# A language-model tower on one core: layer inputs turned by crossbar transfers, scores in 16-bit passes, staging in the list

## What was changed

The layer inputs `x.0`, `x.1` and the MoE input are split in halves while still token-major (`HRX`, `XNP`), and each half pair is turned by two transposing transfers on SyncE's queue. The scores take t in halves (`TT` becomes a pair, with a new VectorE step `t/D`) and run as three 16-bit passes, as does the router with split weights (`rwp`). Loads, splitting and stores of expert weights become rows of the list. The addition of epsilon ahead of each inverse root goes from VectorE to GpSimd.

```diff
-    row("x/P", .45, [("embed.0/D", "o3.0/G")[l]])
-    row("x/A", 1.25, ["x/P"], ["t/P", "v/P", "sc/P"])
-    row("x/D", .74, ["x/A"])
-    row("t/P", 1.35, ["x/D"])
+    row("x/A", .62, [("embed.0/D", "o3.0/G")[l]], ["x/S"])
+    row("x/D", 1.1, ["x/A"])
+    row("x/S", 3.0, ["x/D"], ["t/P", "v/P", "sc/P"])
+    row("t/P", 1.35, ["x/S"])
     row("t/A", .62, ["t/P"], ["sc/P"])
-    row("v/P", 1.35, ["x/D"])
+    row("t/D", .74, ["t/A"])
+    row("v/P", 1.35, ["x/S"])
...
-    row("sc/P", .95, ["t/A"])
+    row("sc/P", .68, ["t/D"])
...
-    row("mstat/D", 1.5, ["z/D"], ["m1/A"])
-    row("mroot/G", 1.4, ["mstat/D"])
+    row("mstat/D", 1.2, ["z/D"], ["m1/A"])
+    row("mroot/G", 1.8, ["mstat/D"])
...
-    row("mx/P", .45, ["fnorm/D"])
-    row("mx/A", 1.25, ["mx/P"], ["router/P", "keep_x/S"])
-    row("mx/D", .74, ["mx/A"])
-    row("keep_x/S", 2.5, ["mx/D"])
-    row("router/P", .95, ["mx/A"])
+    row("mh/A", .62, ["fnorm/D"], ["mt/S"])
+    row("ml/D", 1.1, ["mh/A"])
+    row("mt/S", 3.0, ["ml/D"], ["router/P", "keep_x/S"])
+    row("keep_x/S", 2.5, ["mt/S"])
+    row("router/P", .7, ["mt/S"])
...
 def stage_rows():
-    return [("stage/A", .55, [], [("stage/D", 4)]), ("stage/D", .62, ["stage/A"], [])]
+    rows = []
+    for k in range(3):
+        before = (f"st{k - 1}/D", 1) if k else ("st2/D", 2)
+        rows += [(f"sl{k}/S", .5, [], [before]), (f"arrive{k}/L", 3.0, [f"sl{k}/S"], []),
+                 (f"st{k}/A", .55, [f"arrive{k}/L"], [("keepw/S", 2)]), (f"st{k}/D", .62, [f"st{k}/A"], [])]
+    return rows + [("keepw/S", .5, ["st2/D"], [])]
...
+                def turn_h(g, l):
+                    if g:
+                        for name in ("t", "v", "sc"):
+                            sp.wait_ge(*filled(g - 1, f"{name}.{l}"))
+                    sp.wait_ge(xd_made[l], g + 1)
+                    for j in range(G):
+                        sp.dma_start(HTX[l][:, :, :, j * P:(j + 1) * P].rearrange("p a k t -> p (a k) t"),
+                                     HRX[l][:, j].rearrange("p a d -> p (a d)"), transpose=True).then_inc(hx_ready[l], 16)
...
-                for n in range(NSTAGE, 3 * NX):
-                    sp.wait_ge(stage_low, n - NSTAGE + 1)
-                    load_expert(sp, n)
-                    if n % 3 == 2:
-                        keep_weights(n // 3 - 1)
-                keep_weights(NX - 1)
                 clear(0)
...
-                            i = products(ps(g, n)[:, js], [(TT[l][:, k, js], HTF[l][:, k, js]) for k in range(KB)])
+                            i = products(ps(g, n)[:, js], [(ta[:, k, js], xa[:, k, js]) for k in range(KB)
+                                                           for ta, xa in passes(both(TT[l]), HX2[l])])
...
                     elif stem == "x":
-                        dve.wait_ge(*taken(g, n))
-                        dve.tensor_tensor(flat(HTX[l][:, 1]), flat(HTF[l]), flat(HTX[l][:, 0]), ALU.subtract).then_inc(hx_ready[l], 1)
+                        dve.wait_ge(xa_made[l], g + 1)
+                        dve.tensor_tensor(HRX[l][:, :, 1], H[l], HRX[l][:, :, 0], ALU.subtract).then_inc(xd_made[l], 1)
+                    elif stem == "t":
+                        dve.wait_ge(th_made[l], g + 1)
+                        release(g, n, dve.scalar_tensor_tensor(flat(TT[l][:, 1]), ps(g, n)[:], IWS, flat(TT[l][:, 0]), ALU.mult,
+                                                               ALU.subtract))
```

More of the change, by code:

```diff
@@ L215, in schedule @@
     end, todo = {}, dict.fromkeys(us, 0)
-    clock = dict.fromkeys("PADGS", 0.0)
+    clock = dict.fromkeys("PADGSL", 0.0)
     since, held, bank = [0.0] * banks, [False] * banks, {}
@@ L245, in turn_of @@
     def turn_of(at, g):
-        if at[:5] == "stage":
-            return 4.0 * g - 120.0
+        if at[:2] in ("sl", "st") and at[2] in "012" or at[:3] in ("arr", "kee") and at[4] in "wve":
+            return 12.0 * g - 120.0
         return 1e4 + g if at[0] == "e" and "." not in at else PACE * g - rest[at]
@@ L331, in build @@
         minus_half = sb("minus_half", [P, G])
+        floor_of = {at: sb(f"floor_{at}", [P, G]) for at in "monr"}
         zmax = sb("zmax", [P, G * HEADS])
@@ L403, in build @@
         EMB = tok(cut())
-        H, UM, HM, HR, UO, VO, HTF, TT, HTX, HTY, SM, PT, RT, AP = ([None] * NL for _ in range(14))
+        H, UM, HM, HR, UO, VO, HRX, TT, HTX, HTY, SM, PT, RT, AP = ([None] * NL for _ in range(14))
         for l in range(NL):
@@ L407, in build @@
             UM[l], HM[l], HR[l], UO[l], VO[l] = (tok(cut()) for _ in range(5))
-            HTF[l], TT[l] = (feat(cut()) for _ in range(2))
+            HRX[l] = cut().bitcast(F16).rearrange("p (j a d) -> p j a d", j=G, a=2)
+            TT[l] = pair(cut(), KB)
             HTX[l], HTY[l] = (pair(cut(), KB) for _ in range(2))
@@ L427, in build @@
         BT = cut(2).rearrange("p (a c t) -> p a c t", a=2, c=4)
-        PPT, XF = (feat(cut()) for _ in range(2))
+        PPT = feat(cut())
+        XNP = cut().bitcast(F16).rearrange("p (j a d) -> p j a d", j=G, a=2)
         O, TO, HO, XN = (tok(cut()) for _ in range(4))
@@ L474, in build @@
             [sem(f"{n}{l}") for l in range(NL)]
-            for n in ("x_low_ready", "y_high_ready", "probs_ready", "sums_inverted", "mid_normed", "mid_ready",
+            for n in ("x_turned", "y_high_ready", "probs_ready", "sums_inverted", "mid_normed", "mid_ready",
                       "residual_ready", "hidden_ready", "dn_quarter_done", "out_normed", "out_ready"))
+        xa_made = [sem(f"x_high_made{l}") for l in range(NL)]
+        xd_made = [sem(f"x_low_made{l}") for l in range(NL)]
+        th_made = [sem(f"t_high_made{l}") for l in range(NL)]
         xs_ready = sem("slot_normed")
@@ L479, in build @@
         qe_ready = [sem(f"{n}_tanh_ready") for n in "qk"]
-        fa_ready = [sem(f"f_abs_ready{j}") for j in range(G)]
+        fa_ready = sem("f_abs_ready")
         ve_ready = [sem(f"v_tanh_ready{j}") for j in range(G)]
@@ L528, in build @@
         yg_scaled = sem("y_weighed")
-        var_ready = {at: sem(f"variance_ready_{at}") for at in NORM}
+        var_ready = {at: sem(f"variance_ready_{at}") for at in NORM if at != "r"}
         rstd_ready = {at: sem(f"rstd_ready_{at}") for at in NORM}
@@ L532, in build @@
         pool_step = sem("pool_step")
-        ex_ready = [sem(f"early_rows_loaded{n}") for n in range(NHB)]
+        ex_ready = [sem(f"shared_rows_loaded{n}") for n in range(NHB)]
         et_ready = sem("early_tanh_ready")
@@ L584, in att_dst @@
             return Wao[:, a, k]
+        NSET = 4 * NL + 5
         steps = [0]
@@ L658, in _ @@
                 pool.memset(minus_half[:], -0.5)
+                pool.memset(floor_of["m"][:], EPS)
+                pool.memset(floor_of["o"][:], EPS)
+                pool.memset(floor_of["n"][:], EPS * EPS / (1.0 + EPS))
+                pool.memset(floor_of["r"][:], (2.0 * WS) ** 2 * EPS)
                 pool.memset(ones[:], 1.0)
@@ L752, in build @@
         GROUPS |= {at: NEARLY for at, _, _, _ in early_rows()} | {"ews/S": 1, "tab0/D": 1, "tab1/D": 1, "tab2/D": 1}
-        GROUPS |= {at: 3 * NX for at, _, _, _ in stage_rows()}
+        GROUPS |= {at: NX for at, _, _, _ in stage_rows()}
         ORDER, BANK = schedule(ROWS, GROUPS)
@@ L920, in gate_up @@
                         pe.wait_ge(ws_ready, 16 * NSH)
-                    pe.wait_ge(xpb_ready[g % NHB], 16 * (g // NHB + 1))
+                    pe.wait_ge(ex_ready[g % NHB], 32 * len(range(g % NHB, NEARLY, NHB)) + 16 * (g // NHB + 1))
                 if n >= 2:
@@ L1131, in keep_h, with turn_x @@
                     sp.dma_start(hd[g], flat(HO)).then_inc(ho_stored, 16)
+                def turn_x(g):
+                    if g:
+                        sp.wait_ge(*filled(g - 1, "rl"))
+                        sp.wait_ge(xp_stored, 16 * g)
+                    sp.wait_ge(xn_ready, 2 * g + 2)
+                    for j in range(G):
+                        sp.dma_start(XP[:, :, :, j * P:(j + 1) * P].rearrange("p a k t -> p (a k) t"),
+                                     XNP[:, j].rearrange("p a d -> p (a d)"), transpose=True).then_inc(xm_ready, 16)
+                def turn_h(g, l):
+                    if g:
+                        for name in ("t", "v", "sc"):
+                            sp.wait_ge(*filled(g - 1, f"{name}.{l}"))
+                    sp.wait_ge(xd_made[l], g + 1)
+                    for j in range(G):
+                        sp.dma_start(HTX[l][:, :, :, j * P:(j + 1) * P].rearrange("p a k t -> p (a k) t"),
+                                     HRX[l][:, j].rearrange("p a d -> p (a d)"), transpose=True).then_inc(hx_ready[l], 16)
                 def keep_x(g):
-                    sp.wait_ge(xm_ready, g + 1)
+                    sp.wait_ge(xm_ready, 16 * G * (g + 1))
                     sp.dma_start(xpd[g], XP.rearrange("p a k t -> p (a k t)")).then_inc(xp_stored, 16)
@@ L1141, in keep_weights @@
                 def keep_weights(e):
```

(90 more changed lines are left out.)

113 lines of the change are left out of this document (55 added, 58 removed).

## The computation

```python
h = emb[x] + pos[:Tx][None]
for l in range(2):
    residual = h
    q, k, v = h @ wq[l], h @ wk[l], h @ wv[l]
    wei = jnp.einsum('btd,bsd->bts', q, k) * inv_sqrt_d        # causal mask, softmax
    h = _layer_norm(residual + (attn @ v) @ wo[l], ga[l], ba[l])
    m = relu(h @ wup[l] + bup[l]) @ wdown[l] + bdown[l]
    h = _layer_norm(h + m, gm[l], bm[l])
h = h + slot_attention(_layernorm(h))      # q, k, v, f projections, scan, w_o
h = h + moe(_layernorm(h))                 # softmax(xf @ router_w), top 2 of 8 experts, shared part
```

## Baseline

| | |
|---|---|
| median of 3 runs | 2274.1 us (2268.11 to 2277.15) |
| the profiled execution | 2277.13 us, span 2275.4 us |
| PE / DVE / ACT / POOL busy | 95% / 76% / 65% / 54% |
| 100 to 110 us of the span | PE 6.68 us, DMA share 0.91, granted clock 0.64 |
| 110 to 120 us | PE 9.33 us, granted clock 1.00 |
| 800 to 1,200 us | PE 400.00, DVE 335.02, ACT 299.18, POOL 228.30 us, granted clock 1.00, DMA share 0.22 |
| 1,640 to 1,700 us | PE 54.64 us |
| 1,900 to 2,275 us | PE 356.79, DVE 254.60, DMA share 0.60 |

### One profiled run, no edit

One profiled execution on the slowest core, in us unless ns is written; L12 is line 12 of the kernel. 1 busy time (PEld: TensorE's weight loads), 2 busy tenths in 40 slices (PEclk: granted clock), 3 DMA queues, 4 the chain that ended last, 5 costly groups with the idle time before them and its releaser, 6 DMA issues.

```text
span 2275.4 us, 52285 instructions
## 1 busy us (share of the span) xinstructions
PE 2154.2 (95%) x18981; PEld 1897.5 (83%) x18981; DVE 1737.2 (76%) x4217; ACT 1487.4 (65%) x3347; POOL 1239.1 (54%) x1349
## 2 busy tenths in 40 slices
PE   3399999999999999999999999999897999999998
PEld 2289888888888888888888888888776888898887
DVE  3466788888888888888888888878887665665777
ACT  3467777777777777777677777676642455554555
POOL 0166555655555655555655555545322666664776
PEclk7599999999999999999999999999999999999999
DMA  5900011222111222111221111223343665744676
GB/s 181 306 15 11 6 53 62 71 73 97 61 66 61 75 84 80 66 62 65 72 103 61 66 62 69 75 86 124 110 158 135 204 182 165 252 126 117 209 223 189
DMA packets 135869, 243.73 MB, mean 107 GB/s; under 512 B 22848, under 2 KB 63744, under 8 KB 135616
## 3 DMA queue, kind: packets, MB, share of 16 engines
q1 hardware_dynamic: 98736, 157.87, 19.8%
q0 software_dynamic: 32400, 81.06, 12.1%
q10 hardware_dynamic: 4480, 1.46, 0.3%
HBM read 137.55 MB, written 138.15 MB: 121 GB/s over the span
## 4 chain that ended last, share of the span: by engine, by line
PE 81%; DVE 7%; DMA 4%; ACT 2%; issue 2%; POOL 1%; SPq 0%; DVEq 0%; ACTq 0%; POOLq 0%
PE bank L1184 36%; PE bank L1274 14%; PE bank L891 7%; PE bank L1212 5%; PE bank L1343 5%; PE bank L941 4%; PE bank L1320 3%; PE bank L1253 2%; DMA arena<-xs_by_expert,ridx 2%; PE bank L1300 1%; PE bank L900 1%; PE bank L1395 1%; ACT arena L975 1%; DVE arena L1023 1%; PE bank L1246 1%
## 5 line engine op out<-in xcount | busy, mean ns | idle before, releaser
L1492 ACT ACTIVATE arena<-bank,bupc 128x256 f32<-128x256 f32 (+1 forms) x1024 | 394.3, 503 | 129.4 <-PE bank L1184 127.7
L1274 PE MATMUL bank<-Wdn,arena 128*128 128x256 f16 x3072 | 372.4, 273 | 0.3 <-DVE arena L1750 0.3
L1184 PE MATMUL bank<-arena,Wup 128*128 128x256 f16 x3072 | 362.2, 273 | 2.0 <-DVE arena L1712 1.5
L1274 PEld LDWEIGHTS bank<-Wdn,arena 128*128 128x128 f16 x3072 | 296.4, 98 | 42.2 <-DVE arena L1750 0.5
L1184 PEld LDWEIGHTS bank<-arena,Wup 128*128 128x128 f16 x3072 | 300.5, 98 | 36.9 <-DVE arena L1712 1.7
L891 PE MATMUL bank<-arena 128*128 128x256 f16 x2760 | 321.6, 273 | 5.1 <-DMA arena<-x_pairs 4.1
L891 PEld LDWEIGHTS bank<-arena 128*128 128x128 f16 x2760 | 270.2, 98 | 38.2 <-DMA arena<-x_pairs 5.8
L1428 ACT ACTIVATE arena<-bank 128x512 f32<-128x512 f32 (+2 forms) x352 | 191.3, 563 | 146.7 <-PE bank L1184 136.3
L1750 DVE TENSOR_TENSOR arena<-arena 128x512 f16<-128x512 f32 x256 | 198.4, 787 | 71.3 <-ACT arena L1492 70.3
L1612 POOL TENSOR_TENSOR arena<-arena,gb 128x512 f32<-128x512 f32 x128 | 163.8, 1279 | 127.5 <-ACT arena L1435 124.8
L1606 POOL TENSOR_TENSOR rstd_m<-vare_m,minus_half 128x2 f32<-128x2 f32 x64 | 66.0, 1030 | 240.8 <-DVE vare_m L1700 240.3
(11 more groups left out here) (219 smaller groups left out, 4735.2 us busy)
## 6 DMA issues: line engine op xcount, KB each, us to landing
xs_by_expert<-zero SPq DMA_DIRECT2D x32, 2048.0 KB, 8.0
y_by_slot<-arena SPq DMA_DIRECT2D x71, 256.0 KB, 2.1
h_rows<-arena SPq DMA_DIRECT2D x32, 256.0 KB, 2.1
x_pairs<-arena SPq DMA_DIRECT2D x32, 256.0 KB, 2.0
arena<-x_pairs SPq DMA_DIRECT2D x32, 256.0 KB, 4.6
arena<-h_rows SPq DMA_DIRECT2D x32, 256.0 KB, 4.7
out<-arena SPq DMA_DIRECT2D x32, 256.0 KB, 2.8
expert_weights<-arena SPq DMA_DIRECT2D x10, 768.0 KB, 5.5
```

The lines of the kernel that those rows point to most:

```text
L1184: i = pe.matmul(dst, lhs, rhs, start=(n == 0), stop=(n == len(pairs) - 1))
L1274: i = pe.matmul(ps(g, n)[:, j * D:(j + 1) * D], xa[:, k, j * P:(j + 1) * P], wa[:, k], start=q + j + k + p == 0, stop=q == 3 and j == G - ...
L1492: i = act.activation(dst[:, m], ps(g, n)[:, m * GT:(m + 1) * GT], ACT.Relu, scale=IWS, bias=bupc[:, l, 2 * q + m:2 * q + m + 1])
```

## On the chip

Faster: a run takes 1.5% less time than it did.

The changed kernel took 2241.1 us (median of 4 runs, 2236.16 to 2243.7) where the kernel before took 2275.6 us beside it: ratio 0.9851, 95% interval 0.982 to 0.9882, a gain of about 34 us. The forecast was 2,224 us, 2,185 to 2,285.

The account below looks back on a forecast made before the run. The prediction took TensorE to bound the tower loop: 2274 us before, less 70 for work taken off it, plus 20 for turned inputs queued behind the clearing, start zero, gives 2,224 us, range 2,185 to 2,285.

Parts of the forecast that it names:

- loss of 0.6 us a group: Tower loop: turned inputs wait in SyncE's queue behind the 7.9 us clearing; mostly hidden, 0.6 us a group, 20 us given back.
- zero for the start: Start: staging as list steps may return some of VectorE's 22.4 us wait, but first turned inputs queue among loads; counted zero.
- TensorE sets the pace, and what leaves it shortens the loop: Tower loop: TensorE busy 400.0 of 400 us, about 48 us a group; work removed shortens the kernel unless a new wait appears.
- Scores save 0.66 us a group, the router perhaps 0.2: Tower loop: 16-bit passes cut one layer's scores from 0.98 to 0.65 us, 0.66 for two layers; router perhaps 0.2.
- The twelve transposes save 1.32 us: Tower loop: twelve float32 transposes a group (x of both layers, MoE input) leave TensorE, which a run of twelve holds 1.32 us.
- VectorE and GpSimd have room for their added steps: Tower loop: VectorE, at 84%, gains t's low half and a wider subtraction, GpSimd seven small adds; both have room.
- Gain and loss count in all 32 groups, 70 - 20 us: Tower loop, 110 to 1,640 us: about 2.2 us gained and 0.6 lost a group, over 32 groups 70 and 20 us.
- The end of the loop has no term of its own: End of loop: no separate gain or loss was forecast; the 635 us after the loop were to stay.
- slower by 4 us of standing in every group: Tower loop: turned inputs wait out the clearing, TensorE stands about 4 us a group, 128 us lost, 2,332 us; slower 0.15.

## Looking back

### Why the prediction was right in size, and where its steps failed

The kernel became faster because TensorE, which sets the pace of the tower loop, was given less to do: 2.4 us a group by the timeline, of which 1.58 us reached the period (48.33 to 46.75 us), 32.3 us over groups 0 to 23. The largest part of the measured 34 us is scores and router in 16-bit passes: the kernel before with these alone took 2249.6 us beside 2276.2. The listed staging with the additions moved to GpSimd, not measured apart, gave some 20 us more, and the crossbar transfers took about 13 us back: with all of the change but the transposes put back on TensorE the kernel took 2225.4 us, ratio 0.9794 against 0.9851 for the whole change. That the forecast came near is in part luck: its loss of 0.6 us a group had another cause than the one it gave, and its zero for the start came from two effects that cancelled.

- *TensorE sets the pace, and what leaves it shortens the loop.* Right. With the scores and the router alone in passes it stayed busy for all of 1,000 us, and the period fell by 0.99 us.
- *Scores save 0.66 us a group, the router perhaps 0.2.* The scores take 0.67 us a layer where 0.65 was forecast. The router was mis-sized: it fell from 0.81 to 0.30 us, 0.5.
- *The twelve transposes save 1.32 us.* This step failed. The work left TensorE, but against the kernel that keeps them there the period fell by 0.63 us only: 10.5 us gained over groups 0 to 23, 23.4 lost at the start and the end.
- *0.6 us a group is lost, as turned inputs queue behind the clearing of 2 MB.* The size was near by luck (2.4 us removed, 1.58 gained, 0.8 lost); the cause was another. TensorE waited for turned inputs 1.5 us in all from 150 to 1,560 us. It waited for a bank that VectorE emptied late, because VectorE stood in its fixed order at the norm of the MoE input. There two waits lay one behind the other: for the scatter, which met the clearing and landed in 7.4 us, and for an inverse root that stood behind the scatters in GpSimd's order. With a second buffer for the normed input alone the period did not move (46.74 us); with the scatters behind the root as well it was 46.19.
- *VectorE and GpSimd have room for their added steps.* By load they had (869 and 634 of 1,000 us busy), by order not: the wait just described ran through the fixed orders of these two.
- *Gain and loss count in all 32 groups, 70 - 20 us.* This step failed, and most of the distance from 2,224 to 2,241 us lies in it: 32 groups at 1.58 us would be 50.6 us, and the two profiled executions differ by 38.6. Only up to group 23 do groups come at the steady period. In the kernel before, the last eight come 43 to 23 us apart, and the last mark lies at 1,717.7 us, behind the 1,640 us that was taken for the end of the loop. Up to the mark of group 0 the change gained 1.0 us, and behind group 23 it gained 5.2.
- *The start counts zero.* Right as a sum, by luck: two terms that were not zero cancelled. With the transposes on TensorE and the staging in the list, group 0 came 15.5 us earlier than before. The crossbar took 14.5 of that: between 50 and 130 us TensorE waited 29.3 us for the first turned inputs, where with the transposes on TensorE it waited 16.5 us for the embedded input itself.
- *The end of the loop has no term of its own.* It needed one: the changed kernel idled TensorE 16.7 us between 1,200 and 1,600 us, 11.3 of it in two stops of 5.65 us at the same norm, behind a scatter that had not landed, and right behind the second stop its granted clock was 0.50. With a second buffer for the normed input these stops went and the kernel took 2216.9 us. Nor did the stretch behind the loop stay as it was: from the last group's mark to the end it took 543.0 us, 14.7 less than before, for a cause that stays open.

The forecast of slower by 4 us of standing in every group did not come about: TensorE was idle 8.0 us in all between 200 and 1,200 us, over 21 periods.

### What to carry to other kernels

Count a gain per group only over the groups that run at the steady period, and give the fill and the drain terms of their own: here a transfer in place of a short TensorE step saved 0.63 us a period and cost 14.5 us of fill. When work leaves the engine that sets the pace, look at once for a closed chain through the fixed orders of the others, and expect a second wait right behind the first: taking away the last one alone left the period where it was. A stop of the pacing engine also costs what the lower clock behind it takes (0.50 to 0.66 here). A buffer that a scatter still reads holds up an in-order engine for everything behind the overwrite, not only for the overwriting step.

### What the runs showed of the hardware that was not expected

- A transposing transfer of 128 x 512 16-bit values holds SyncE's queue for 1.19 us at least and 1.26 in the median, where a plain store of 256 KB holds it 0.33 us, and it lands in 2.5 us.
- Issuing the scatter from GpSimd and the clearing from SyncE gave neither its own lane: with both in flight the DMA share was 0.98 from 1,015 to 1,020 us (in the kernel before, the clearing alone brought it to 1.01) and the scatter landed in 7.4 us, not 2.4. The Trainium skill, DMA: Bandwidth & Descriptors, section Rules for kernel authors, says that transfers of different issuers run on the same 16 DMA engines and interleave; the trace agrees (7.36 us).
- VectorE's subtraction of two SBUF tiles took 0.68 us alone and 1.76 us while GpSimd worked on large tiles. In the changed kernel, VectorE and then GpSimd:

```profile
1045.06 0.68 DVE L1795 TENSOR_TENSOR arena<-arena 128x512 f16<-128x512 f32 x1
...
1047.27 1.76 DVE L1795 TENSOR_TENSOR arena<-arena 128x512 f16<-128x512 f32 x1
```

```profile
1045.88 2.60 POOL L1652 TENSOR_TENSOR arena<-arena,gb 128x512 f32<-128x512 f32 x2 [1.81 <-ACT arena L1470]
1048.44 1.71 POOL L1656 TENSOR_TENSOR arena<-arena,gb 128x512 f32<-128x512 f32 x1
```

  The Trainium skill, SBUF — State Buffer, section Who interferes with whom, says that a VectorE instruction with two SBUF inputs contends with a GpSimd instruction that reads SBUF; the trace agrees (0.68 against 1.76 us). In the mean that subtraction took 976 ns in the changed kernel and 787 before. This did not hold the period: with a second buffer for the normed MoE input and the scatters moved behind the inverse root it fell to 46.19 us, with VectorE busier still (914.67 of 1,000 us, 869.28 in the changed kernel).
